# Attention rotations in three whole operations, output tiles added by VectorE, and the second expert layer's slots filled in the middle norm

## The edit

A rotation of one tile's q (or k) was two groups of three operations on 256 elements to a partition, each group in one unit, so that q and k took four units in six; it becomes three operations on 512 elements, each in a unit of its own, with the sine laid out four times over by the host (two of them negated) and the swap of the halves done by a negative step. The tile for raw projections gets three slots, in place of two. ScalarE no longer copies the output tiles out of PSUM for GpSimd to add: VectorE adds each to the residual straight from PSUM. GpSimd adds only the bias, in unit 30, ahead of the output tiles. The second slot list is filled in the middle norm, after its loads, which all get a buffer.

```diff
 def stage_tok(...):
-            for s in slots:
-                n = s.shape[0] // 128
-                sp.dma_start(s.rearrange("(s p) c -> p s c", p=128), empty[:, 0:n]).then_inc(filled, 16)
+            sp.dma_start(slots.rearrange("(s p) c -> p s c", p=128), empty[:]).then_inc(filled, 16)
...
 def stage_norm(...):
-    S = 4
+    S = B
+        empty = m.sb("empty", [128, slots.shape[0] // 128, D + 1])
...
                 sp.dma_start(y[:, b % S], tiles(added[b])).then_inc(loaded[b % S], 16)
+            sp.wait_ge(empty_made, 2)
+            sp.dma_start(slots.rearrange("(s p) c -> p s c", p=128), empty[:]).then_inc(filled, 16)
+            sp.wait_ge(filled, 16)
...
         def _(pool):
             make_identity(nc, pool, ident, ident_made)
+            nc.gpsimd.memset(empty[:], 0.0).then_inc(empty_made, 1)
+            pool.wait_ge(empty_made, 1)
+            nc.gpsimd.iota(empty[:, :, D].bitcast(mybir.dt.int32), pattern=[[128, empty.shape[1]]], base=2 * B * L,
+                           channel_multiplier=1).then_inc(empty_made, 1)
...
 def stage_attn(...):
-        raw = m.sb("raw", [T, 2, HEADS, DH])
+        raw = m.sb("raw", [T, 3, HEADS, DH])
...
             def store(b):
-                sp.wait_ge(res_step, 2 * b + 2)
+                sp.wait_ge(out_evac, NT * b + NT)
...
             def project(n, na, b, par, k, part):        # ScalarE
-                    if not (isinstance(b, int) and b == 0 and k == 0):
-                        act.wait_ge(roped_ready, 2 * (NT * b + k) - 1 + part)
-                    nc.scalar.activation(raw[:, part]...
+                    if not (isinstance(b, int) and b == 0 and 2 * k + part < 3):
+                        act.wait_ge(roped_ready, 2 * (NT * b + k) + part - 2)
+                    nc.scalar.activation(raw[:, (2 * k + part) % 3]...
...
                 def evac(kind, x, tiles, at):           # ScalarE
-                        nc.scalar.activation(ob[:, x], po[0:T, 0:D], ACT.Copy).then_inc(out_evac, 1)
...
+                def add_tile(b, kind, k, at):           # VectorE, at the same places
+                    if kind == "v":
+                        return
+                    if k == 0:
+                        dve.wait_ge(res_biased, b + 1)
+                    dve.wait_ge(po_done, at + 1)
+                    nc.vector.tensor_tensor(res[:, k], po[0:T, 0:D], res[:, k], ALU.add).then_inc(out_evac, 1)
+                    dve.wait_ge(out_evac, NT * b + k + 1)
+                    dve.sem_inc(po_free, 1)
...
-            def rope(b, par, k, part, third):           # GpSimd
-                nc.gpsimd.tensor_tensor(quarters(dst), x1, m0, ALU.mult)
-                nc.gpsimd.tensor_tensor(quarters(tmp[:]), x2, m1, ALU.mult).then_inc(rope_step, 1)
-                pool.wait_ge(rope_step, base + 1)
-                ins = nc.gpsimd.tensor_tensor(dst, dst, tmp[:], op)
+            def rope(b, par, k, part, op):
+                if op == 0:
+                    pool.wait_ge(pp_act, raw_count(b, k, part))
+                    nc.gpsimd.tensor_tensor(out..., x..., c, ALU.mult).then_inc(cos_done, 1)
+                elif op == 1:
+                    pool.wait_ge(cos_done, n + 1)
+                    nc.gpsimd.tensor_tensor(x, x, sin[:, k].unsqueeze(1).to_broadcast([T, HEADS, DH]),
+                                            ALU.mult).then_inc(sin_done, 1)
+                else:
+                    pool.wait_ge(sin_done, n + 1)
+                    swapped = bass.AP(raw, s * HEADS * DH + DH // 2, [[3 * HEADS * DH, T], [DH, HEADS], [-(DH // 2), 2], [1, DH // 2]])
+                    nc.gpsimd.tensor_tensor(halves_of, halves_of, swapped, ALU.add).then_inc(roped_ready, 1)
...
-            def finish(b):
-                nc.gpsimd.tensor_tensor(res[:], res[:], b_o[:]..., ALU.add).then_inc(res_step, 1)
-                nc.gpsimd.tensor_tensor(res[:], res[:], ob[:], ALU.add).then_inc(res_step, 1)
+            def add_bias(b):
+                nc.gpsimd.tensor_tensor(res[:], res[:], b_o[:]..., ALU.add).then_inc(res_biased, 1)
...
-                    if u == 10 and not first:
-                        finish(q - 1)
+                    if u == 30:
+                        add_bias(q)
                     if more:
                         k, off = (u - 5) // 6, (u - 5) % 6
-                        if 0 <= k < NT and off < 4:
-                            rope(q + 1, 1 - par, k, off // 2, off % 2)
+                        if 0 <= k < NT:
+                            rope(q + 1, 1 - par, k, off // 3, off % 3)
```

More of the change, by code:

```diff
@@ L164, in stage_tok @@
         x = m.sb("x", [C_IN, B, L])
-        empty = m.sb("empty", [128, slots[-1].shape[0] // 128, D + 1])
+        empty = m.sb("empty", [128, slots.shape[0] // 128, D + 1])
         ypad = m.sb("ypad", [D, 2, L + 2])
@@ L210, in _ @@
                 sp.dma_start(xln_s[2 * b + 1], bwd[:, b % 2]).then_inc(bwd_stored[b % 2], 16)
-            sp.wait_ge(filled, 16 * len(slots))
+            sp.wait_ge(filled, 16)
             for s in range(2):
@@ L974, in _, with stage_norm @@
             run(dve, turn)
-def stage_norm(nc, a, stage, h_in, added, xT_s, res_s):
-    S = 4
+def stage_norm(nc, a, stage, h_in, added, xT_s, res_s, slots):
+    S = B
     with ExitStack() as ctx:
@@ L992, in stage_norm @@
         h_ready, var_ready, rstd_ready, xn_ready = m.sem("h_ready"), m.sem("var_ready"), m.sem("rstd_ready"), m.sem("xn_ready")
+        empty_made, filled = m.sem("empty_made"), m.sem("filled")
         turned, xT_ready = m.sem("turned"), m.sem("xT_ready")
@@ L1697, in stage_attn @@
         b_o = m.sb("b_o", [T, D])
-        cos, sin = m.sb("cos", [T, NT, DH // 4]), m.sb("sin", [T, NT, DH // 4])
+        cos, sin = m.sb("cos", [T, NT, DH // 4]), m.sb("sin", [T, NT, DH])
         ident = m.sb("ident", [128, 128])
         xT = m.sb("xT", [D, L])
-        raw = m.sb("raw", [T, 2, HEADS, DH])
-        tmp = m.sb("tmp", [T, HEADS, DH // 2])
+        raw = m.sb("raw", [T, 3, HEADS, DH])
         roped = m.sb("roped", [T, 2, NT, 2, HEADS, DH])
@@ L1712, in stage_attn @@
         gate = m.sb("gate", [T, 2, NT, HEADS])
-        res, ob = m.sb("res", [T, NT, D]), m.sb("ob", [T, NT, D])
+        res = m.sb("res", [T, NT, D])
         sc = [m.ps(f"sc{s}") for s in range(2)]
@@ L1725, in stage_attn @@
         pp_done, pp_free, pp_act = m.sem("pp_done"), m.sem("pp_free"), m.sem("pp_act")
-        roped_ready, rope_step = m.sem("roped_ready"), m.sem("rope_step")
+        roped_ready, cos_done, sin_done = m.sem("roped_ready"), m.sem("cos_done"), m.sem("sin_done")
         gt_ready, ge_ready, gate_step, gate_ready = m.sem("gt_ready"), m.sem("ge_ready"), m.sem("gate_step"), m.sem("gate_ready")
-        res_step, stored = m.sem("res_step"), m.sem("stored")
+        res_biased, stored = m.sem("res_biased"), m.sem("stored")
         N_W = 7
@@ L1994, in project @@
                 if part < 2:
-                    if not (isinstance(b, int) and b == 0 and k == 0):
-                        act.wait_ge(roped_ready, 2 * (NT * b + k) - 1 + part)
-                    nc.scalar.activation(raw[:, part].rearrange("p h c -> p (h c)"), pp[0:T, :], ACT.Copy,
+                    if not (isinstance(b, int) and b == 0 and 2 * k + part < 3):
+                        act.wait_ge(roped_ready, 2 * (NT * b + k) + part - 2)
+                    nc.scalar.activation(raw[:, (2 * k + part) % 3].rearrange("p h c -> p (h c)"), pp[0:T, :], ACT.Copy,
                                          scale=-SCALE if part == 0 else 1.0).then_inc(pp_act, 1)
@@ L2035, in evac @@
                 def evac(kind, x, tiles, at):
-                    if kind == "v" and NT - 1 not in tiles:
+                    if kind == "o" or NT - 1 not in tiles:
                         return
                     act.wait_ge(po_done, at + 1)
[L2039 to L2045, removed]
-                        nc.scalar.activation(ob[:, x], po[0:T, 0:D], ACT.Copy).then_inc(out_evac, 1)
-                        act.wait_ge(out_evac, NT * (q - 1) + x + 1)
+                    hd, g = x // 2 % HEADS, x % 2
+                    nc.scalar.activation(oT[:, hd, g * H:(g + 1) * H], po[:, 0:H], ACT.Copy).then_inc(pv_done, 1)
+                    act.wait_ge(pv_done, GROUPS * q + x + 1)
                     act.sem_inc(po_free, 1)
@@ L2065, in turn @@
                             for kind, x, tiles, at in po_uses(q + 1, u - UNITS, place, False, True):
[L2066 to L2074, removed]
+                                evac(kind, x + GROUPS, tiles, at)
             turns(turn)(act)
@@ L2144, in turn @@
                     steps.get(2 * u, nothing)()
+                    for kind, x, tiles, at in po_uses(q, u, 0, first):
+                        add_tile(q - 1, kind, x, at)
                     if not first or u >= LAG:
                         lo(u - LAG)
+                    for kind, x, tiles, at in po_uses(q, u, 1, first):
+                        add_tile(q - 1, kind, x, at)
                     steps.get(2 * u + 1, nothing)()
```

(58 more changed lines are left out.)

## What the kernel has to compute

```python
def _apply_rope(x, cos, sin):
    b, h, n, dh = x.shape
    xr = x.reshape(b, h, n, dh // 2, 2)
    x1, x2 = xr[..., 0], xr[..., 1]
    o1 = x1 * cos - x2 * sin
    o2 = x1 * sin + x2 * cos
    return jnp.stack([o1, o2], axis=-1).reshape(b, h, n, dh)
...
q = _apply_rope(q, cos, sin)
k = _apply_rope(k, cos, sin)
dots = jnp.einsum('bhid,bhjd->bhij', q, k) * scale
attn = jax.nn.softmax(dots, axis=-1)
gates = jax.nn.sigmoid(x @ w_gates + b_gates)
out = jnp.einsum('bhij,bhjd->bhid', attn, v) * gates.transpose(0, 2, 1)[..., None]
return out.transpose(0, 2, 1, 3).reshape(b, n, h * dh) @ w_out + b_out
...
h = h + _L0_ffn_ref(_layernorm(h, axis=-1), ...)
h = h + _L1_attn_ref(_layernorm(h, axis=-1), ...)   # the norm before it is the "middle norm"
```

## Where the time went without the edit

| | before |
|---|---|
| median of 3 runs | 4203.0 us |
| the profiled execution's own time | 4211.87 us |
| its span | 4210.1 us |
| busy in the span: PE, DVE, ACT, POOL | 72%, 66%, 52%, 71% |
| tokenizer, to about | 140 us |
| middle norm | 2128 to 2233 us |
| attention: prologue, then 8 batches | 2234 to 3590 us |

### One profiled run, no edit

How to read it: one execution, slowest core, us unless ns; L and a number is a source line. 1 busy time by engine, 2 the same in 40 slices (tenths; PEclk the granted TensorE clock), 3 DMA queues, 4 the chain that set the end, 5 groups by cost and what they waited for, 6 DMA issues and landing times. The chain is left out here.

```text
span 4210.1 us, 56777 instructions
## 1 busy us (share of the span) xinstructions
PE 3030.8 (72%) x13196; PEld 2077.0 (49%) x13196; DVE 2770.9 (66%) x5618; ACT 2177.8 (52%) x4411; POOL 2996.6 (71%) x3425
## 2 busy tenths in 40 slices
PE   4288898888898898432804999989988999202880
PEld 2134444444444443232701787777777788202770
DVE  4288888888888888652721777667667777412762
ACT  3355555555555555341501777767767777402650
POOL 5388898888888889665515878878879875465550
PEclk8589998999889999756955999999999999556995
DMA  9354443444444444453631010111111101422763
GB/s 146 100 130 104 104 105 95 102 99 101 106 102 106 101 104 102 115 163 103 222 99 49 23 34 23 27 31 28 27 25 26 34 22 24 143 73 88 230 215 91
DMA packets 287877, 380.95 MB, mean 90 GB/s; under 512 B 30100, under 2 KB 250133, under 8 KB 277541
## 3 DMA queue, kind: packets, MB, share of 16 engines
q1 hardware_dynamic: 237180, 311.98, 29.4%
q10 hardware_dynamic: 32872, 43.67, 3.1%
q0 software_dynamic: 17472, 21.66, 1.7%
HBM read 269.71 MB, written 82.86 MB: 84 GB/s over the span
## 5 line engine op out<-in xcount | busy, mean ns | idle before, releaser
L879 POOL TENSOR_TENSOR mb_dbu<-mb_du,mb_bb 128x375 f32<-128x375 f32 x1024 | 941.9, 941 | 135.2 <-DVE mb_hs L965 64.3
L830 ACT ACTIVATE mb_da<-mb_dt,mb_a_neg 128x375 f32<-128x375 f32 x1024 | 558.1, 568 | 336.8 <-DVE mb_hs L965 295.2
L2220 POOL TENSOR_TENSOR at_pr<-at_pr,at_gs 125x750 f32<-125x750 f32 x384 | 552.3, 1438 | 30.2
L2133 DVE TENSOR_TENSOR at_plo<-at_pt,at_phi 125x375 fp32r<-125x375 f32 x768 | 385.2, 543 | 265.3 <-ACT at_phi L2022 255.0
L720 PE MATMUL mb_py<-mb_hcd,mb_ident 128*128 128x375 f32 x1152 | 533.6, 551 | 27.2 <-DVE mb_hcd L957 27.2
L965 DVE TENSOR_TENSOR_SCAN mb_hs<-mb_da,mb_hs,mb_dbu 128x375 f32<-128x375 f32 x512 | 487.6, 983 | 13.2 <-ACT mb_da L830 6.9
L965 DVE TENSOR_TENSOR_SCAN mb_hs<-mb_da,mb_dbu 128x375 f32<-128x375 f32 x512 | 455.3, 924 | 58.4 <-ACT mb_da L830 26.9
L865 POOL TENSOR_TENSOR mb_hcp<-mb_hs,mb_cc 128x375 f32<-128x375 f32 x448 | 424.7, 948 | 92.2 <-DVE mb_hs L965 84.1
L2022 ACT ACTIVATE at_phi<-at_pt 125x375 fp32r<-125x375 f32 x768 | 331.7, 484 | 134.4 <-PE at_pt L1928 123.7
L2141 DVE TENSOR_REDUCE at_nm<-at_sc 125x1 f32<-125x750 f32 x384 | 356.8, 929 | 62.6 <-PE at_sc L1916 62.5
L957 DVE TENSOR_TENSOR mb_hcd<-mb_hs,mb_cb 128x375 f32<-128x375 f32 x576 | 301.7, 526 | 129.7 <-PE mb_cb L703 127.8
(11 more groups left out here) (242 smaller groups left out, 6270.1 us busy)
## 6 DMA issues: line engine op xcount, KB each, us to landing
mb_bb<-brow SPq DMA_DIRECT2D x128, 750.0 KB, 5.6
f_wb<-wsc SPq DMA_DIRECT2D x62, 1028.0 KB, 5.2
mb_cc<-brow SPq DMA_DIRECT2D x224, 187.5 KB, 3.3
wsc<-f_ws ACTq DMA_DIRECT2D x16, 1024.0 KB, 7.1
at_khh<-at_khh SPq DMA_DIRECT2D x64, 187.5 KB, 2.5
at_kll<-at_kll SPq DMA_DIRECT2D x64, 187.5 KB, 2.9
f_xg<-xs SPq DMA_DIRECT2D x62, 193.5 KB, 5.4
f_wf<-in_f_W ACTq DMA_DIRECT2D x32, 256.0 KB, 5.7
```

The costliest lines, as they stand in the source:

```text
L830: nc.scalar.activation(da[:, j % DA, 0:H], dt[:, d, c, k * H:(k + 1) * H], ACT.Exp, scale=a_neg[:, d, c, n:n + 1]).then_inc(da_ready, 1)
L879: nc.gpsimd.tensor_tensor(dbu[:, j % 4], du[:, d, c, k * H:(k + 1) * H], bb[:, g % 4, n % BN], ALU.mult).then_inc(dbu_ready, 1)
L2133: nc.vector.tensor_tensor(plo[dst], pt[0:T, g, 0:3 * T].rearrange("p (k t) -> p k t", k=3), phi[dst], ALU.subtract).then_inc(lo_ready, 1)
L2220: nc.gpsimd.tensor_tensor(pr[:, u % 3], pr[:, u % 3], gs[:, c:c + 1].to_broadcast([T, L]), ALU.mult).then_inc(scaled, 1)
```

## On the chip

New time over old: 0.988, so faster.

| | before | after |
|---|---|---|
| median | 4203.66 us (4200.02 to 4208.47, 4 runs) | 4153.94 us (4140.73 to 4165.2, 4 runs) |
| ratio | | 0.988, 95% interval 0.9848 to 0.9912 |
| profiled execution: its own time, span | 4211.87, 4210.1 us | 4140.73, 4139.0 us |

The change takes 49.7 us off, between 37 and 64 by the interval. The forecast of 4123 us was 31 us too low, and 4153.94 lies in its range. Cut at a fixed instruction near the start of each stage (Mamba's first scan, the first operation of an expert layer on its normed rows, the first constant that the norm and attention set), they show where the gain came from, and what was lost again.

What follows compares the result with a forecast made beforehand. The prediction took GpSimd to set the pace in attention's rotation stretch, with TensorE's busy time as floor: 4203 - 73 (seven batches) - 5 (prologue) - 2 (last batch's end), the fill's 27s cancelling, = 4123 us, range 4090 to 4158.

Steps and rivals of the forecast that it cites:

- GpSimd sets the pace in seven of eight batches: Attention, about 79 us of each 159 us batch: GpSimd busy 72.64 us, otherwise waiting on its own results; TensorE idle 9.6.
- operations on 512 elements take 1.29 us: Attention's rotations: by a line through 256 and 768 elements, three new operations take 3.87 us, against 4.4 for six old.
- 10.5 us a batch: Attention: the gain counted per batch after TensorE's floor and its own waits, 73 us for seven batches.
- 13 us of GpSimd's time: Attention, each batch: 11 us off 12 rotations at about 0.9 each, and 2 us off the residual addition.
- a TensorE floor 14 us away: Attention: TensorE is busy 145.1 of a batch's 159 us, taken as the limit on what a batch can gain.
- 2 for one residual addition of 768 elements: Attention, each batch: GpSimd no longer does this addition, saving 2 us of its time.
- The prologue's 12 rotations, in a row, give 5 us: Attention's prologue: 12 rotations done in a row get shorter, a gain of 5 us.
- Output tiles change engine for nothing: Attention: the output tiles move where TensorE is the limit, so no gain was counted.
- The end of the last batch: Attention's last batch: its end was counted as a gain of 2 us.
- The fill costs the norm what it spared the tokenizer, 27 us each: Second slot list's fill of 7546.5 KB: tokenizer minus 27 us, middle norm plus 27, cancelling.
- the 18 us that I had counted to hide behind: Middle norm: last stores and loads freed from their buffers hide about 18 of the fill's some 45 us.
- 80 us of forecast gain: Attention's gains in the sum: 73 us for seven batches, 5 for the prologue, 2 for the last batch's end.

## Review

### Why the prediction had the direction right and was 31 us too low

The main cause is that GpSimd set the pace in the part of each batch where it rotates the next batch's queries and keys, and that the rotations now cost it less. Before, the profile shows no wait of GpSimd there but on its own results, with 72.64 us busy of 79. Six operations of 0.73 us on 256 elements, with those waits, made 4.9 us a rotation; three of 1.24 us from start to start make 3.7. About half of that is shorter work and the rest waits that are gone; the two were not timed apart. For 12 rotations that is 14 us of GpSimd's time a batch. The kernel got 8: batches two to seven went from 160.8 to 152.7 us on average. With the attention change alone the kernel took 4136.5 us, 60 less than before (ratio 0.9857). Of this, VectorE adding the output tiles, alone with the old rotations, is not a part that can be measured (ratio 0.9982, 0.9961 to 1.0004, attention 1373.2 us against 1373.9), nor is a third slot for raw projections beside it (ratio 0.9999). But the new rotations need that slot: with two, the kernel took 4244 us, 48 more than the kernel before on the same chip, since a rotation spread over three units holds its slot until after ScalarE needs it. The third slot takes 2048 bytes of a partition, and the tile that ScalarE no longer writes gave 3072, so the room is one use of the output tiles' move to VectorE. The new rotations without VectorE's adds were not tried.

Point by point:

- *GpSimd sets the pace in seven of eight batches; operations on 512 elements take 1.29 us.* Right: they took 1.28, with a repeated or a swapped operand too, and most units with a rotation operation now take 2.90 us, which is GpSimd's own time without a gap.
- *10.5 us a batch, as 13 us of GpSimd's time meet a TensorE floor 14 us away.* The mechanism was right and the size too large. The seven batches gave 57.7 us, 8.2 each, and not 73. The idle time of TensorE went from 13.9 us a batch to 6.8 only. The step that failed is that I took busy time, 145.1 us, for the floor, with 3.5 us left for waits. The floor is near 152: with two thirds of the rotations left out altogether, a batch still took 152.1 us on average, against 152.7 with all of them, and TensorE was busy 145.4 of 152. Six units with a projection in them took 18.4 us with the whole rotation as with a third of it, TensorE busy 17.2 of them, where they had taken 19.7. Which of the waits among TensorE, ScalarE and VectorE fill the rest was not separated.
- *Of the 13 us, 2 for one residual addition of 768 elements that GpSimd no longer does.* Wrong: with this alone, and the old rotations, the first seven batches took 1116.6 us where they had taken 1110.9. The unit that lost both additions went only from 5.67 to 4.18 us, as GpSimd then waits for the others, and the unit that the bias moved to went from 4.17 to 5.94.
- *The prologue's 12 rotations, in a row, give 5 us.* Wrong: the prologue, from the stage's start to the first scaling, took 87.4 us before and 86.5 after. GpSimd had rotated a tile in 9.4 us there and now needs 7.8, but TensorE projects one in 9.08, before and after. Its granted clock is 0.50 there, and for each of the three products of a tile it waits until the one PSUM tile has been copied away. The prologue follows it, and GpSimd's gain became idle time, as the lines below show.
- *Output tiles change engine for nothing.* Right by the trace: attention took 1373.2 us with it alone. The end of the last batch gave some 5 us where I had 2.
- *The fill costs the norm what it spared the tokenizer, 27 us each.* Wrong: moved alone, it made the kernel 15.5 us slower (ratio 1.0037, 1.0016 to 1.0057). The tokenizer's part was about right, 21 to 29 us. The term that was mis-sized is the norm's, 33 to 38 us. From VectorE's last addition to the stage's end it was 17 us before (2216.5 to 2233.7) and 55 after (2171.5 to 2226.7). So the fill had about the 18 us that I had counted to hide behind, but it held the queues for some 52 us, together with the last stores at 167 GB/s, where I had 45. The freed load buffers, which I had counted on too, brought 0.9 us.

So 80 us of forecast gain became 64 by the traces of attention, less 15 for the fill: 49, and 49.7 were measured. The time stayed in the forecast range although the fill's loss was not foreseen.

The prologue in the kernel after. TensorE, whose three products of 2.07 us and waits of 1.41, 0.73 and 0.73 make the 9.08 us of a tile:

```profile
2266.47 2.07 PE L1898 MATMUL at_pp<-at_w_qkv,at_xT 128*125 128x512 f32 x2 [1.41 <-DVE at_v L2093]
2269.27 2.07 PE L1898 MATMUL at_pp<-at_w_qkv,at_xT 128*125 128x512 f32 x2 [0.73 <-ACTq L2007]
2272.07 2.07 PE L1898 MATMUL at_pp<-at_w_qkv,at_xT 128*125 128x512 f32 x2 [0.73 <-ACTq L2007]
2275.55 2.07 PE L1898 MATMUL at_pp<-at_w_qkv,at_xT 128*125 128x512 f32 x2 [1.41 <-DVE at_v L2093]
```

GpSimd, which now waits 1.24 us a tile (the first operation of a tile's rotations, 9.09 us apart), and the stretch's busy times:

```profile
2269.25 1.26 POOL L2181 TENSOR_TENSOR at_roped<-at_raw,at_cos 125x512 f32<-125x512 f32 x1 [1.24 <-ACT at_raw L2004]
...
2278.34 1.26 POOL L2181 TENSOR_TENSOR at_roped<-at_raw,at_cos 125x512 f32<-125x512 f32 x1 [1.24 <-ACT at_raw L2004]
```

```profile
2240.00:2290.00 50.00, 34.23 (x34) 7.91 (x32) 3.45 (x5) 10.01 (x17) 40.18 (x32) 0.50 0.01 3
```

The granted clock is 0.50, the lower of TensorE's two levels, with TensorE busy 34.23 of 50 us here, and was 0.98 in the rotation stretch, with 74.84 of 79. By the page "TensorE: Matmul & The Clock Gate" of the Trainium skill, Part 1, the lower level is the default and activity releases it; these rows do not speak against that.

### What to carry to other kernels

When one engine sets the pace of a pipeline, the gain from shortening its work ends at the next engine's real period, which is its busy time and its waits on neighbours together; leaving most of that engine's work out tells it better than the idle time of the next engine (152.1 us a batch here, where its busy time had promised 145). Spreading an operation over more steps keeps its buffers longer: count the slots again, as a missing one cost 110 us of attention here where an extra one with the old rotations brought nothing. A transfer moved to another stage is worth the work it is hidden behind there, so look for how long that stage still computes and stores after its last load, 17 us here for a fill of 52.

### What the runs showed of the hardware

Two engines can wait for each other around a ring: with two slots for raw projections ScalarE waited up to 7.0 us for GpSimd, 35 times in seven batches, and in the turn shown GpSimd then waited 3.38 us for what follows ScalarE's exponential. The norm's traffic while it loads, in rows of 512 bytes, ran at 120 GB/s with four buffers (2128 to 2205 us) and at 122 with eight (2084 to 2161); with the fill behind it the traffic was 167. Stages that no change had touched differed by up to 11 us between executions of these kernels, so a term of 5 us is not settled by the lengths of such a stage in two single traces.
